# The last batch's attention mix from 16-bit pieces turned by DMA, in a gated cross-attention block

### Which function is being tuned?

```python
query = jnp.einsum('bnc,dc->bnd', ctx, Wq) + bq          # ctx [4, 512, 256], Wq [128, 256]
key = jnp.einsum('bnc,dc->bnd', ctx, Wk) + bk
attention = softmax(jnp.einsum('bnd,bmd->bnm', query, key), axis=-1)
x = x + jnp.tanh(g_xattn[0]) * jnp.einsum('bln,bmn->blm', layernorm(x), attention)
n = layernorm(x)
g = jnp.einsum('th,ih->ti', n, gate_w) * gate_s          # weights in {-1, 0, 1}
u = jnp.einsum('th,ih->ti', n, up_w) * up_s
out = jnp.einsum('ti,hi->th', silu(g) * u, down_w) * down_s
x = x + jnp.tanh(g_ffn[0]) * out
```

### What does the change do?

Batch 3's x is no longer loaded transposed. ScalarE normalises its rows, ScalarE and GpSimd split them and its attention into 16-bit pieces, and DMA turns both. `last_mix` takes the mix from those pieces: high·high for all tiles, then the two products with a low piece. Batch 3's scores are made in two halves, one in the middle of `mix(1)` and one between the halves of `turn_attention(2)`; their exponentials go to a buffer of their own, `work3`, which lies where batch 0's turned rows come later. gate_up(0) comes after `last_mix`, and batch 0's `norm` after batch 3's pieces. Nothing is left for `shift(3)`.

```diff
+        x_rows = nc.alloc_sbuf_tensor_at("x_rows", [P, 2, T, S], f16, offset=xraw_at)
+        a_rows = nc.alloc_sbuf_tensor_at("a_rows", [P, 2, T, S], f16, offset=csp1_at)
+        x_turned = nc.alloc_sbuf_tensor_at("x_turned", [P, 2, T, T, P], f16, offset=rows01_at + 4 * T * S)
+        work3 = nc.alloc_sbuf_tensor_at("work3", [P, T, S], f32, offset=rows01_at)
+        a_turned = nc.alloc_sbuf_tensor_at("a_turned", [P, 2, T, T, P], f16, offset=hid_at)
...
             def load_weights(u):
                 if u == RAW - 1:
-                    sp.wait_ge(proj_done, 2 * B)
+                    sp.wait_ge(attn_hi_in, 2 * DMA)
+                    sp.wait_ge(attn_lo_in, 2 * DMA)
...
+            def turn_x(piece, h):
+                sp.wait_ge((x_rows_hi, x_rows_lo)[piece], h + 1)
+                sp.dma_start(x_turned[:, piece, 2 * h:2 * h + 2, :, :].rearrange("p t k l -> p (t k) l"),
+                             x_rows[:, piece, 2 * h:2 * h + 2, :].rearrange("p t m -> p (t m)"),
+                             transpose=True).then_inc((x_hi_in, x_lo_in)[piece], DMA)
+
+            def turn_attention(piece, h):
+                sp.wait_ge((attn_hi, attn_lo)[piece], h + 1)
+                sp.dma_start(a_turned[:, piece, 2 * h:2 * h + 2, :, :].rearrange("p t k l -> p (t k) l"),
+                             a_rows[:, piece, 2 * h:2 * h + 2, :].rearrange("p t m -> p (t m)"),
+                             transpose=True).then_inc((attn_hi_in, attn_lo_in)[piece], DMA)
...
             load_xt(2)
-            load_xt(3)
+            turn_attention(HI, 0)
+            turn_attention(LO, 0)
+            turn_x(HI, 0)
+            turn_attention(HI, 1)
+            turn_x(HI, 1)
+            turn_x(LO, 0)
+            turn_attention(LO, 1)
+            turn_x(LO, 1)
             turn_rows(0)
...
-            def scores(b):
+            def scores(b, tiles=range(T)):
...
-                for t in range(T):
+                for t in tiles:
...
+            def last_mix():
+                for steps, ends in ([(HI, HI)], False), ([(HI, LO), (LO, HI)], True):
+                    for t in range(T):
+                        if not ends:
+                            pe.wait_ge(x1_added, (B - 2) * T + t + 1)
+                        for n, (xp, ap) in enumerate(steps):
+                            if t == 0:
+                                pe.wait_ge(attn_hi_in if ap == HI else attn_lo_in, 2 * DMA)
+                                pe.wait_ge(x_hi_in if xp == HI else x_lo_in, 2 * DMA)
+                            for k in range(T):
+                                last = MM(slot[:, t, :], x_turned[:, xp, t, k, :], a_turned[:, ap, :, k, :],
+                                          start=(not ends and k == 0), stop=(ends and n == 1 and k == T - 1))
+                        if ends:
                             last.then_inc(mix_done, 1)
...
-            for b in range(B):
+            for b in range(LAST_BATCH):
                 turn_attention(b, 0)
-                if b < B - 1:
+                if b < 2:
                     scores(b + 1)
                 else:
-                    gate_up(0)
+                    scores(3, (2, 3))
                 turn_attention(b, 1)
                 mix(b, (0, 1))
                 if b == 0:
                     project(3)
+                if b == 1:
+                    scores(3, (0, 1))
                 mix(b, (2,))
                 if b == 0:
                     pe.wait_ge(prods_summed, 1)
                     pe.wait_ge(exp_done, T + 3)
                     MM(sc[:, 2, 0:1], ones[:, :], prod_sum[:, 0:1], start=True, stop=True).then_inc(bound_total, 1)
                 mix(b, (3,))
+            last_mix()
+            gate_up(0)
...
-                A(work[:, t, :], sc[:, t, :], ACT.Exp, bias=nmax[:, t:t + 1],
+                A((work3 if b == LAST_BATCH else work)[:, t, :], sc[:, t, :], ACT.Exp, bias=nmax[:, t:t + 1],
...
+            def attention_hi(h):
+                act.wait_ge(attn_ready, LAST_BATCH * T + 2 * h + 2)
+                A(a_rows[:, HI, 2 * h:2 * h + 2, :], work3[:, 2 * h:2 * h + 2, :], ACT.Copy).then_inc(attn_hi, 1)
+
+            def normal_x(tiles):
+                act.wait_ge(x_shift_ready, 1)
+                for t in tiles:
+                    r = LAST_BATCH * T + t
+                    A(xn[:, t, :], X[:, r, :], ACT.Identity, bias=nb[:, r:r + 1], scale=rs[:, t:t + 1]).then_inc(x_normed, 1)
+
+            def normal_x_hi(h):
+                act.wait_ge(x_normed, 2 * h + 2)
+                act.wait_ge(xt_lo, LAST_BATCH * T)
+                A(x_rows[:, HI, 2 * h:2 * h + 2, :], xn[:, 2 * h:2 * h + 2, :], ACT.Copy).then_inc(x_rows_hi, 1)
...
+                if b == 0:
+                    act.wait_ge(x_rows_lo, 2)
...
-            for b in range(B - 1):
+            for b in range(2):
                 turned_hi_half(b, 0)
                 if b == 0:
                     x_hi(0, 2)
                     x_hi(0, 3)
                     context_hi(3)
-                if b == 2:
-                    x_hi(2, 3)
-                    norm_hi(0, 0)
-                    norm_hi(0, 1)
                 turned_hi_half(b, 1)
                 for t in range(T):
                     exp(b + 1, t)
@@ -707,16 +778,28 @@
                     x_hi(1, 0)
                 x_hi(b + 1, 1)
                 if b > 0:
-                    weights_hi(b - 1)
+                    exp(3, 0)
+                    exp(3, 1)
                 x_hi(b + 1, 2)
-                if b == 1:
-                    norm(0)
-                else:
-                    x_hi(b + 1, 3)
-            b = B - 1
-            turned_hi_half(b, 0)
-            weights_hi(2)
-            turned_hi_half(b, 1)
+                if b > 0:
+                    attention_hi(0)
+                x_hi(b + 1, 3)
+            turned_hi_half(2, 0)
+            normal_x((0, 1))
+            turned_hi_half(2, 1)
+            normal_x((2, 3))
+            exp(3, 2)
+            exp(3, 3)
+            normal_x_hi(0)
+            attention_hi(1)
+            normal_x_hi(1)
+            norm(0)
+            norm_hi(0, 0)
+            norm_hi(0, 1)
+            for u in range(AHEAD + 1):
+                weights_hi(u)
+
+            A(silu_first[:, :], ones[:, 0:1], ACT.Silu)
...
-                    if n in (3 * NU + 6, 3 * NU + 8):
-                        shift(3, n - 3 * NU - 6)
-                        shift(3, n - 3 * NU - 5)
...
+                sums = rsum
+                if b == LAST_BATCH:
+                    dve.wait_ge(attn_ready, LAST_BATCH * T)
+                    sums = rsmall
+                    V.tensor_scalar(rsmall[:, t:t + n], rsum[:, t:t + n], 1.0 / ATT, None, ALU.mult).then_inc(sums_small, n)
+                    dve.wait_ge(sums_small, t + n)
+                V.reciprocal(rinv[:, t:t + n], sums[:, t:t + n]).then_inc(inv_ready, n)
...
+                row = (work3 if b == LAST_BATCH else work)[:, t, :]
+                V.tensor_scalar(row, row, rinv[:, t:t + 1], None, ALU.mult).then_inc(attn_ready, 1)
...
+            def normal_x_shift():
+                dve.wait_ge(rstd_ready, B)
+                V.scalar_tensor_tensor(out=nb[:, LAST_BATCH * T:B * T], in0=mv[:, :, 0], scalar=-1.0, in1=rs[:, :],
+                                       op0=ALU.mult, op1=ALU.mult).then_inc(x_shift_ready, 1)
...
+                c = min(b * T + t, LAST_BATCH * T)
+                V.scalar_tensor_tensor(out=row, in0=slot[:, t, :], scalar=s1[:, c:c + 1],
...
+            turned_lo_half(1, 0)
+            for t in range(T):
+                row_max(2, t)
+            turned_lo_half(1, 1)
+            inverse_sums(2, 0, 2)
+            row_stats(2, (0,))
+            inverse_sums(2, 2, 2)
+            mix_scale(1)
+            V.tensor_scalar(s1[:, LAST_BATCH * T:LAST_BATCH * T + 1], tg[:, 0:1], 1.0 / (ROWS * ATT), None,
+                            ALU.mult).then_inc(mix_scale_ready, 1)
...
+            x1(1, 0)
+            row_stats(2, (1, 2, 3))
+            mean_scale(2)
+            x1(1, 1)
+            row_max(3, 0)
+            row_max(3, 1)
+            row_stats(3, (0, 1))
+            mix_scale(2)
+            row_stats(3, (2, 3))
+            mean_scale(3)
+            inverse_sums(3, 0, 2)
+            divide(3, 0)
+            divide(3, 1)
+            normal_x_shift()
+            x1(1, 2)
+            x1(1, 3)
+
+            turned_lo_half(2, 0)
+            row_max(3, 2)
+            row_max(3, 3)
+            turned_lo_half(2, 1)
+            row_stats2(0, (0, 1, 2))
+            inverse_sums(3, 2, 2)
+            divide(3, 2)
+            divide(3, 3)
+            row_stats2(0, (3,))
+            variance2(0)
...
+            x1(2, 0)
+            shift2(0)
+            row_stats2(1, (0,))
+            x1(2, 1)
+            row_stats2(1, (1, 2, 3))
+            x1(2, 2)
             variance2(1)
-            mix_scale(B - 1)
+            x1(2, 3)
+            norm_lo(0, 0)
+            norm_lo(0, 1)
             shift2(1)
...
```

(22 more changed lines are left out.)

### What does the profiler show before the change?

How to read it: one execution, slowest core, us unless ns; L and a number is a source line. 1 busy time by engine, 2 the same in 40 slices (tenths; PEclk the granted TensorE clock), 3 DMA queues, 4 the chain that set the end, 5 groups by cost and what they waited for, 6 DMA issues and landing times.

```text
span 301.6 us, 4818 instructions
## 1 busy us (share of the span) xinstructions
PE 293.4 (97%) x1818; PEld 206.2 (68%) x1818; DVE 251.5 (83%) x421; ACT 161.4 (54%) x246; POOL 79.0 (26%) x65
## 2 busy tenths in 40 slices
PE   7999999999999999999999999999999999999992
PEld 7788888786844444467777777777777777777641
DVE  3879889797868999997989889899798879788764
ACT  3797559977546666654553435555554432255320
POOL 1337533525100001000542505206544300510030
PEclk9999999999999999999999999999999999999999
DMA  7922990291208669200307400303244300030004
GB/s 232 429 109 75 425 374 0 76 231 78 89 15 293 161 143 266 46 0 0 72 1 130 81 2 0 141 0 73 48 92 72 139 2 0 2 139 3 0 1 145
DMA packets 34634, 31.56 MB, mean 105 GB/s; under 512 B 30256, under 2 KB 30512, under 8 KB 33200
## 3 DMA queue, kind: packets, MB, share of 16 engines
q1 hardware_dynamic: 34320, 30.69, 34.4%
q10 hardware_dynamic: 288, 0.52, 0.5%
HBM read 19.67 MB, written 4.19 MB: 79 GB/s over the span
## 4 chain that ended last, share of the span: by engine, by line
PE 81%; DVE 7%; ACT 4%; DMA 4%; POOL 2%; issue 1%; SPq 0%; DVEq 0%
PE sc L448 32%; PE slot L491 24%; PE sc L440 14%; PE slot L422 7%; DMA xraw<-xT 2%; DMA craw<-ctxT 2%; DVE st L845 1%; PE slot L377 1%; POOL xs L1259 1%; DVE mixT L866 1%; ACT xn L643 1%; DVE qk_mem L827 1%; ACT work L617 1%; DVE nmax L832 1%; POOL rs L1269 1%
## 5 line engine op out<-in xcount | busy, mean ns | idle before, releaser
L491 PE MATMUL slot<-W,hid 128*128 128x512 f16 x346 | 94.6, 379 | 0.0
L448 PE MATMUL sc<-rows,W_sums 128*128 128x256 f16 x448 | 58.7, 273 | 0.0
L743 ACT ACTIVATE hid<-work 128x512 f16<-128x512 f32 x44 | 27.7, 630 | 53.1 <-DVE work L1077 33.7
L448 PEld LDWEIGHTS sc<-rows,W_sums 128*128 128x128 f16 x448 | 43.8, 98 | 17.0
L448 PE MATMUL sc<-rows,W 128*128 128x256 f16 x384 | 49.8, 273 | 0.0
L448 PEld LDWEIGHTS sc<-rows,W 128*128 128x128 f16 x384 | 37.6, 98 | 14.6
L738 ACT ACTIVATE craw<-craw,usc 128x512 f32<-128x512 f32 x32 | 21.4, 715 | 48.9 <-issue 48.9
L491 PEld LDWEIGHTS slot<-W,hid 128*128 128x128 f16 x346 | 33.8, 98 | 16.7
L422 PE MATMUL slot<-mixT,xs 128*128 128x512 f32 x192 | 45.1, 392 | 0.1
L440 PE MATMUL sc<-rows,W 128*128 128x512 f16 x192 | 43.2, 379 | 0.0
L422 PEld LDWEIGHTS slot<-mixT,xs 128*128 128x128 f32 x192 | 35.7, 188 | 7.6 <-DVE mixT L866 0.3
(11 more groups left out here) (122 smaller groups left out, 405.9 us busy)
## 6 DMA issues: line engine op xcount, KB each, us to landing
wraw<-wu SPq DMA_DIRECT2D x8, 768.0 KB, 4.5
xraw<-xT SPq DMA_DIRECT2D x4, 1024.0 KB, 5.6
X<-x SPq DMA_DIRECT2D x4, 1024.0 KB, 10.4
out<-xraw SPq DMA_DIRECT2D x3, 1024.0 KB, 3.9
up_sum<-wu SPq DMA_DIRECT2D x3, 768.0 KB, 5.3
craw<-ctxT SPq DMA_DIRECT2D x3, 512.0 KB, 6.2
out<-xraw SPq DMA_DIRECT2D x3, 256.0 KB, 2.6
craw<-ctxT ACTq DMA_DIRECT2D x2, 256.0 KB, 3.8
```

Source lines behind the costliest of these rows:

```text
L448: last = MM(sc[:, bank, j * H:(j + 1) * H], weight(n + j, which, k), rows_block((n + j) // NU, ap, slice(blk, blk + 1))[:, 0, :, k, :], st ...
L491: return MM(slot[:, t, :], hid16[:, hp, n % T, t * P:(t + 1) * P], down_weight(n), start=(n % NU == 0 and hp == HI), stop=(stop and hp == LO))
L743: A(hid16[:, HI, n % T, :], hid[:, n % 2, :], ACT.Copy).then_inc(hid_hi, 1)
```

### What were the times without the change?

| | us |
|---|---|
| median of 3 runs (302.77 to 303.88) | 303.49 |
| the profiled execution's own time | 303.31 |
| its span in the profile | 301.6 |
| TensorE matmul busy (share of span) | 293.4 (97%) |
| VectorE busy | 251.5 (83%) |
| ScalarE busy | 161.4 (54%) |
| GpSimd busy | 79.0 (26%) |

### Faster or slower?

The edit cost 1.6% of the run time.

The changed kernel takes 308.24 us (median of 4 runs, 307.79 to 308.79) against 303.35 us for the kernel before on the same chip: ratio 1.0163, 95% interval [1.0147, 1.0179]. It is 4.9 us slower; 302.0 us was forecast, with 304.4 as the upper bound.

What follows compares the result with a forecast made beforehand. TensorE's instruction list was taken to bound the stretch from 56.4 us to the end of the mixes. Savings of 1.74 + 0.57 = 2.31 us, less 0.8 us of waits, left about 1.5 us: 302.0 us, range 300.9 to 304.4.

Steps and rivals of the forecast that it cites:

- What leaves TensorE's list: Last batch's sixteen attention transposes, 1.74 us, and its mix of 48 products, 10.92 to 10.35 us: 2.31 us won.
- mix(2) starts some 0.3 us later: On TensorE, x1(1) and batch 2's hi copy queue behind the new work; mix(2) then ends near 68 us.
- The last high pieces near 64 us: ScalarE gives batch 3's last high pieces near 64 us; GpSimd follows until 69.4 us, last turn lands near 72.5 us.
- term of 0.8 us for all waits: TensorE's waits for the new chain ending in DMA, put at 0.8 us together, leaving about 1.5 us gain.
- Batch 0's rows "near 78.7 us": After GpSimd's 69.4 us, norm(0), two copies, a subtraction and landing; last_mix ends at 78.4 to 78.6 us.
- The strongest way to the other side: Steps from ScalarE through GpSimd to norm(0) hand on 4 us later, TensorE stands: about 306 us; slower had chance 0.20.

### Why was the prediction wrong?

The forecast was 302.0 us (300.9 to 304.4); the kernel took 308.24 us, 4.9 us more than before. **The main cause: TensorE waits for its helpers, most of all for batch 3's turned pieces, which come later than TensorE is ready for them.** A kernel without TensorE's new waits took 301.20 us (mix(2)'s inputs made ahead of batch 3's work, last_mix and the first two gate_up on operands that are there, batch 0's normalisation left out). With last_mix's wait for the turned pieces put back alone it took 305.50 us, 4.3 of the 7.0 us that the change loses: a wait of 2.75 us and 1.7 us of slower products behind it. Second is the order in which VectorE and ScalarE serve mix(2): put back alone, 2.2 us.

In the changed kernel one loss hides the other. From the start of mix(1) to gate_up(1) its trace is 6.4 us longer than that of the kernel without the waits: 2.2 us are waits before mix(2), 1.5 us slower products in mix(2), and 2.7 us waits for the turned x, for x1(2) and for batch 0's rows. As mix(2) ends late, the turned x costs only 0.45 us there. With last_mix and gate_up(0) freed of their operands the kernel still took 306.56 us; with the order mended it took 306.77 us, and the turned x then cost a wait of 2.65 us.

- **What leaves TensorE's list: right.** It was priced at 2.31 us, from sixteen transposes and cheaper products. Without the new waits the kernel was 0.6% faster than before (ratio 0.992 to 0.9962, that is 1.2 to 2.4 us), and gate_up(1) started 2.1 us earlier in its trace. The 48 products on 16-bit pieces ran in 10.53 us from first start to last end where nothing held them; 10.35 us was forecast from issue alone.
- **"mix(2) starts some 0.3 us later": wrong, some 2.3 us.** It started at 59.40 us against 56.45 us before, of which 0.7 us was that execution's own. The second half of batch 2's turned attention needs x1(1,2) and x1(1,3). These stood in VectorE's queue behind batch 3's maxima, statistics, divisions and shift, and were done at 57.1 us; TensorE waited 1.14 us for them and 1.07 us for the low half of the turned attention.
- **"The last high pieces near 64 us": the step that failed.** ScalarE ended them at 68.6 us. The forecast prices the work of ScalarE, GpSimd and the DMA on this path and has no term for VectorE, though batch 3's divisions stand in its queue. VectorE was busy almost without a break from 48 to 54 us; the first divisions began at 54.68 us, and ScalarE stood 3.3 us for them. The term of 0.8 us for all waits was 5.0 us by the trace: 1.14, 1.07, 0.45, 0.85 inside last_mix (its span was 11.38 us instead of 10.53) and 1.44. VectorE's order is not all of it: with that mended the last high piece came at 66.2 us, still 2 us behind the forecast, and the turned x at 70.0 us, when mix(2) had ended at 67.4 us.
- **Operations on VectorE that GpSimd holds: not in the forecast.** Two divisions took 2.77 us beside a GpSimd subtraction instead of 0.90 us, which made the last attention pieces 1.9 us later; with the two moved to ScalarE the kernel took 307.33 us, 0.9 us less.
- **Batch 0's rows "near 78.7 us": 85.2 us.** The chain was named in the right order: last subtraction, norm(0), two copies, subtraction, landing. 3.7 us of the 6.5 are its late start, as GpSimd ended its last subtraction at 73.1 us and not at 69.4. Another 2.3 us are a term that the forecast put at nothing: SyncE issues the four turns one behind the other, 1.3 us each, so the last low piece, ready at 79.6 us, was issued at 81.9 us. The sum to 78.7 us comes out with a subtraction of 1.2 us, VectorE's, where the one priced is GpSimd's of 2.13 us. By these times the rows without SyncE's queue would have come before last_mix ended at 83.9 us and cost no wait; no run tried that.
- **The granted clock: not in the forecast.** In the changed kernel it was 0.68 from 60 to 64 us, behind the two waits before mix(2), whose products took 12.66 instead of 11.2 us.
- **The strongest way to the other side** was each step handing on later, with TensorE standing 4 us before last_mix and gate_up(0) and a time of about 306 us. The way came true, the place and the size only in part: TensorE stood 1.9 us before these two, 0.85 us inside last_mix and 2.2 us before mix(2), and the slower products came on top, so the time was 308.24 us. Slower was given a chance of 0.20.

### What carries over to other kernels?

When a change takes instructions off the busiest engine and gives more to its helpers, lay out every helper's whole queue in order, above all the one that looks fast per instruction, and the queue that issues the transfers; here a chain over three engines and the DMA was late mostly by what stood ahead of its links. Put what the busy engine needs next ahead of the preparation of what it needs later. And test such a change by taking all new waits away at once, then putting one back: cures tried singly each gave 0.9 to 1.7 us here, and hid that the waits cost 7.0 us together.

### What did the runs show of the hardware?

A wait of TensorE can be paid twice. The changed kernel's stretches around its two waits before mix(2). The columns are the stretch, its length, busy time (and instructions) of TensorE, of its weight loads, of VectorE, ScalarE and GpSimd, then the granted clock, the share of the DMA engines and GB/s:

```profile
57.00:60.00 3.00, 1.67 (x10) 1.36 (x11) 2.00 (x4) 3.00 (x5) 3.00 (x2) 0.86 0.45 87
60.00:64.00 4.00, 4.00 (x14) 3.18 (x13) 3.86 (x8) 4.00 (x8) 0.10 (x1) 0.68 0.34 66
64.00:68.00 4.00, 4.00 (x19) 3.32 (x18) 3.93 (x11) 1.45 (x3) 2.24 (x2) 1.00 0.34 66
```

Between 60 and 64 us TensorE started 14 matmuls at a mean of 0.68 of full speed, 19 in the next 4 us at 1.00; taken by single microseconds, the clock was 0.50 (1.2 GHz) from 60 to 62 us. It is not sure to happen. The same two waits were followed by full speed in the profiled execution of the kernel that had only them, and in others of its runs the mean clock fell to 0.991 and the time rose from some 302.5 to 305.2 us. In the changed kernel the wait of 1.44 us before gate_up(0) was followed by 1.00. And the mean clock of a run does not always tell its time: with the order alone mended, runs at 0.999 took 306.48 and 307.10 us, one at 0.986 took 307.06 us.

VectorE can be held for as long as a GpSimd instruction runs. Timeline of the changed kernel, VectorE (DVE) and GpSimd (POOL):

```profile
63.83 2.77 DVE L927 TENSOR_SCALAR work<-work,rinv 128x512 f32<-128x512 f32 x2
64.17 2.15 POOL L1402 TENSOR_TENSOR x_rows<-xn,x_rows 128x1024 f16<-128x1024 f32 x1 [4.07 <-ACT x_rows L690]
68.88 2.14 POOL L1397 TENSOR_TENSOR a_rows<-work,a_rows 128x1024 f16<-128x1024 f32 x1
68.94 2.09 DVE L985 SCALAR_TENSOR_TENSOR nb<-mv,rs 128x4 f32<-128x4 f32 x1
71.56 0.73 DVE L968 SCALAR_TENSOR_TENSOR X<-slot,s,X 128x512 f32<-128x512 f32 x1
```

shift2(0) (L985), which makes batch 0's shift and is four elements wide, takes 2.09 us where its other runs take 0.15: it started 0.06 us after GpSimd's subtraction and ended with it, at 71.03 against 71.02 us. x1 (L968), with one input in PSUM, runs its usual 0.73 us in the middle of the next GpSimd subtraction (70.98 to 73.11 us). The Trainium skill, "SBUF — State Buffer", section "SBUF: two separate sides", says that VectorE and GpSimd share one pair of ports as an exclusive lock, taken for the whole instruction by whichever starts first, on VectorE's side by operations in a 2-port mode or, against a GpSimd operation that reads SBUF, with two SBUF inputs; the trace agrees, with 2.09 us for 0.15 and 0.73 us unchanged.
